# Gathers of the first three tiles paced through the preparation of a DLRM tower; one half of the preparation moved behind the first pairs; index rows made long

## The chip, the cores and the metric

One NeuronCore of a Trainium2 chip runs the kernel. The metric is the device time of one execution in microseconds. The engines are TensorE (PE, its weight loads PEld), VectorE (DVE), ScalarE (ACT), GpSimd (POOL) and SyncE (SP); each works through its own list of instructions and they meet only at semaphores.

## The reference

A batch of 2048 samples has 26 categorical fields and 16 dense values. Each field's id picks a row of 32 numbers from its table. Two layers of a compressed interaction network follow, then three dense layers:

```python
e  = stack([tbl_f[ids[:, f]] for f in range(26)], axis=1)        # 2048 x 26 x 32
x1 = einsum('bik,bjk,hij->bhk', e, e, W1) + b1                   # H = 128
x2 = einsum('bik,bjk,hij->bhk', x1, e, W2) + b2                  # H = 128
z  = concat([x1, x2], axis=1).sum(-1)                            # 2048 x 256
h  = relu(concat([z, dense_ctx], 1) @ W_top1 + b_top1)           # 512
h  = relu(h @ W_top2 + b_top2)                                   # 256
y  = h @ W_top3
```

## The kernel before, in words

Because the sum over the 32 embedding numbers comes last, the kernel never forms x1 or x2. It folds W1 and W2 into one table `v` of third-order coefficients (the preparation) and then, for each of 16 tiles of 128 samples, forms products of pairs of fields, sums their third-order moments and multiplies the moments with `v`.

**Preparation.** PE makes it in numbered jobs; each job fills one PSUM bank of a ring of four, raises the semaphore `prep_full` by one, and ACT empties the bank and raises `prep_out` (lines 692 to 712). There are 4 jobs for the dense inputs, 7 for transposed W2 (L815), 26 that multiply W2 by the symmetric W1 (L822; ACT moves 13 of the results to `moved[0]` in the area `work` and 13 to `moved[1]` in `t_area`, L702), and 21 that make `v`. The constants `AFTER_W2T`, `AFTER_MOVED`, `AFTER_V0`, `AFTER_V1` and `PREPS` are the job numbers 11, 37, 50, 54 and 58. The 21 jobs are one for the constants (L837), four with the cross terms (L839), eight for half c = 0 and eight for half c = 1 (L843 and L845, a pair of matmuls for each of 26 columns in a half). The jobs of half c = 0 need `extra[0]`, those of half c = 1 need `extra[1]` (the waits on `extra_ready`, lines 830 to 833). DVE makes `extra[c]` out of `moved[c]` (lines 514 to 530): thirteen scalings (L518), then thirteen triples of a memset, an add and a copy (L525, L526, L529). Beside that DVE splits the short tables (L490, L494) and the dense layers' weights (L538 to L547) into high and low parts.

**A tile** on PE (`step`, from L961): 16 units of 8 matmuls (L869), the lookups of the ten shortest tables as one-hot matmuls for the next tile (L910, two parts inside the units, ahead of units 3 and 9), the first dense layer of two tiles at every other tile (L933), the second dense layer (L955) and the product with `v` for the tile before (`cin`, L885 and L891). DVE brings the lookups into `emb` (L476), transposes `emb` to `embT` in two halves of 13 fields (L619, each half waits for the gathers of its fields), and forms the pairs in two halves of the groups (`make_pairs`, L635 and L637); between the halves it builds the next tile's one-hot matrix (L460, L465). Then come the packing of moments (L568 to L586) and the low parts of the dense layers. ACT empties the units' banks (L739) and fills a block-diagonal matrix from `embT` (L723).

**Gathers.** POOL issues one indirect DMA for each field and tile (L385): 26 for tile 0, and 16 for every later tile (the ten short tables are looked up on PE from tile 1 on), 266 in all. `emb` has two buffers. Before: tile 0's 26 gathers wait for nothing but the ids; gather j of tile 1 waits until `prep_full` is `AFTER_W2T + 13 + 2j`; gather j of tile t from 2 on waits for the mark number j + 1 that PE raises in `progress` during tile t - 2. The marks of a tile stand at units 1, 4, 6, 8, 10, 12, 14, 15, at the last but one matmul of each part of the lookups, in the second dense layer, and at every sixth of 30 terms of `cin`: 16 in a full tile.

**Indices.** For the one-hot matrix SP loads, for each tile from 1 on, the 10 x 128 ids of the short fields to 125 partitions, all the same (L330): `short_ids` is 10 x 2048, so a partition gets ten rows of 512 bytes. There are 15 such loads; from tile 2 on each waits until DVE has used up the one before (`left_ready`).

## Time and profile before

| | us |
|---|---|
| median of three runs | 595.36 (588.33 to 602.74) |
| the profiled execution | 582.33 |
| its span, first to last instruction | 580.5 |
| PE busy | 514.6 (89%) |
| PEld busy | 498.4 (86%) |
| DVE busy | 452.9 (78%) |
| POOL busy | 369.0 (64%) |
| ACT busy | 256.5 (44%) |

Durations come from the one profiled execution. A row of the timeline gives the start and the busy time of one instruction, or of neighbours of one line merged with their count, and in brackets the idle time of the engine just before it, with what ended that wait. "issue" is a wait for nothing that the profile shows, "remote" a wait whose releaser the profile does not know.

### The profile page before, as it was taken

The numbers are of one execution on the slowest core, as the hardware profiler recorded it, in microseconds if no ns is written. First come the engines' busy times: TensorE is split into PE (matmuls) and PEld (weight loads), VectorE is DVE, ScalarE is ACT, GpSimd is POOL, SyncE is SP. The second block draws the span as 40 slices with busy tenths as digits, with TensorE's granted clock in tenths as the row PEclk, the third lists the DMA queues.
The fourth block names the chain that finished last, engine by engine and source line by source line (L and its number), as shares of the span: only waits on it lengthen the run. The fifth ranks groups of instructions, "written<-read, shape, count | busy, mean of one in ns | idle before, by whom it ended". The sixth has DMA issues, their size and how long they took to land.

```text
span 580.5 us, 13690 instructions
## 1 busy us (share of the span) xinstructions
PE 514.6 (89%) x5314; PEld 498.4 (86%) x5314; DVE 452.9 (78%) x1253; ACT 256.5 (44%) x528; POOL 369.0 (64%) x275
## 2 busy tenths in 40 slices
PE   3953988975999999898999799998999789999997
PEld 3632978974999989798999798998999789999987
DVE  6543995939999999497979886797989963997652
ACT  6621674435463554253535253526353432555501
POOL 5775483667788888677777775485868883750100
PEclk9985989997999999799999988999999797999999
DMA  6540003132221313111212222030304130000000
GB/s 191 162 71 15 6 14 44 19 45 28 38 33 32 41 25 48 15 32 30 33 29 28 36 29 31 8 46 14 44 14 48 20 48 6 8 8 2 1 1 2
DMA packets 30925, 19.58 MB, mean 34 GB/s; under 512 B 5171, under 2 KB 30326, under 8 KB 30761
## 3 DMA queue, kind: packets, MB, share of 16 engines
q1 hardware_dynamic: 22377, 14.73, 10.6%
q0 software_dynamic: 8512, 4.38, 9.9%
q8 instruction: 22, 0.36, 0.3%
q14 instruction: 14, 0.11, 0.1%
HBM read 19.08 MB, written 0.01 MB: 33 GB/s over the span
## 4 chain that ended last, share of the span: by engine, by line
PE 83%; issue 5%; another core or an unknown queue 4%; ACT 3%; DVE 3%; DMA 1%; SPq 0%; ACTq 0%; DVEq 0%
PE psum L869 36%; PE psum L891 18%; PE psum L910 10%; PE psum L955 4%; PE psum L933 4%; PE psum L885 3%; PE psum L822 2%; PE psum L843 2%; PE psum L845 2%; ACT v L710 1%; DVE work L637 1%; DMA t_area<-in_L_rec_W 1%; PE psum L815 1%; ACT diag L723 1%
## 5 line engine op out<-in xcount | busy, mean ns | idle before, releaser
L385 POOL DMA_INDIRECT emb<-in_tbl,idx x266 | 366.3, 1377 | 148.9 <-issue 70.3
L869 PE MATMUL psum<-diag,work 128*109 128x108 f32 x2048 | 224.8, 270 | 26.0 <-issue 15.3
L869 PEld LDWEIGHTS psum<-diag,work 128*109 128x109 f32 x2048 | 216.0, 185 | 29.7 <-issue 18.3
L739 ACT COPY t_area<-psum 109x432 f32<-109x432 f32 x256 | 130.0, 521 | 173.3 <-PE psum L869 144.5
L637 DVE TENSOR_TENSOR work<-embT 128x32 f32<-128x32 f32 (+12 forms) x416 | 129.2, 386 | 0.0
L723 ACT COPY diag<-embT 32x416 f32<-32x416 f32 x128 | 69.9, 546 | 9.2 <-DVE embT L619 7.7
L910 PE MATMUL psum<-table_parts,onehot 125*128 125x96 bf16 x1350 | 66.1, 207 | 8.7 <-issue 6.9
L910 PEld LDWEIGHTS psum<-table_parts,onehot 125*128 125x128 bf16 x1350 | 61.8, 98 | 11.5 <-issue 11.4
L891 PE MATMUL psum<-t_area,v 128*128 128x128 f32 x608 | 70.5, 275 | 0.0
L891 PEld LDWEIGHTS psum<-t_area,v 128*128 128x128 f32 x608 | 69.2, 192 | 0.0
L465 DVE TENSOR_SCALAR onehot<-ids_left 125x1280 bf16<-125x1280 bf16 (+1 forms) x150 | 57.3, 453 | 0.5
L891 PE MATMUL psum<-work,v 124*128 124x128 f32 x384 | 45.5, 275 | 0.0
L891 PEld LDWEIGHTS psum<-work,v 124*128 124x128 f32 x384 | 44.2, 192 | 0.0
L476 DVE TENSOR_REDUCE emb<-psum 128x96 f32<-128x288 f32 (+2 forms) x75 | 22.0, 350 | 27.5 <-remote 20.5
L568 DVE COPY work<-t_area 28x1536 f32<-28x1536 f32 x32 | 31.2, 974 | 9.9 <-ACT t_area L739 9.3
L746 ACT CAST z_hi<-psum 128x128 fp32r<-128x128 f32 x16 | 4.3, 266 | 70.3 <-PE psum L891 70.3
L602 DVE SCALAR_TENSOR_TENSOR h_lo<-psum,h_hi 128x512 fp32r<-128x512 f32 x15 | 10.4, 692 | 26.7 <-ACT h_hi L757 24.9
L619 DVE STREAM_TRANSPOSE embT<-emb 128x416 f32<-128x416 f32 x32 | 28.3, 967 | 2.6 <-DVE emb L476 1.9
L843 PE MATMUL psum<-t_area 128*92 128x128 f32 (+13 forms) x104 | 21.4, 289 | 9.3 <-ACT v L710 9.3
L710 ACT COPY v<-psum 64x128 f32<-64x128 f32 (+17 forms) x56 | 17.8, 342 | 26.2 <-remote 15.6
L580 DVE COPY work<-t_area 13x512 f32<-13x512 f32 (+1 forms) x64 | 26.5, 414 | 0.9
L586 DVE COPY t_area<-t_area 64x1664 f32<-64x1664 f32 (+2 forms) x48 | 26.7, 609 | 0.5
(103 smaller groups left out, 471.3 us busy)
## 6 DMA issues: line engine op xcount, KB each, us to landing
ids_all<-in_short_ids SPq DMA_DIRECT2D x15, 625.0 KB
emb<-in_tbl,idx POOLq DMA_INDIRECT x266
t_area<-in_L_rec_W SPq DMA_DIRECT2D x1, 1664.0 KB
work<-in_W_top SPq DMA_DIRECT2D x2, 512.0 KB
onehot<-in_tbl SPq DMA_DIRECT2D x5, 156.2 KB
onehot<-in_tbl SPq DMA_DIRECT2D x5, 125.0 KB
t_area<-in_L_rec_W SPq DMA_DIRECT2D x1, 338.0 KB, 3.4
idx<-in_ids SPq DMA_DIRECT2D x4, 52.0 KB, 1.9
```

The source lines that it names most:

```text
L385: eng.indirect_dma_start(emb[n][:, f * K:(f + 1) * K], None, tables[f], bass.IndirectOffsetOnAxis(ap=idx[:, t * F + f:t * F + f + 1], axis=0),
L465: last = nc.vector.tensor_scalar(onehot[:, ONEHOT_AT[c]:ONEHOT_AT[c + 1], :], ids_left[:, BY_CHUNK[c]:SHORTS, :], float(c), None, ALU.is_e ...
L568: nc.vector.tensor_copy(into[first:first + UPPER, P28:P28 + N28, :], tsum[upper, n, other_at:other_at + N28, :])
L586: last = nc.vector.tensor_copy(tsum[LOW:2 * LOW, n, dst:dst + count, :], tsum[0:LOW, n, src:src + count, :])
L619: nc.vector.transpose(e[:, :, c * HF:(c + 1) * HF].rearrange("p g m -> p m g"), emb[n][:, c * HF * K:(c + 1) * HF * K].rearrange("p (m k) ...
L637: last = nc.vector.tensor_tensor(pairs[:, half, :, :, tri(r):tri(r) + r + 1], halves[:, g, :, 0:r + 1], halves[:, g, :, r:r + 1].broadcast ...
L723: last = nc.scalar.copy(diag[part, g, q, 0:F], embT[n][part, g, :])
L739: nc.scalar.copy(dst, src).then_inc(t_out, 1)
L843: nc.tensor.matmul(dst, w1p[:, c, 0:rows], w2T[:, m, :], start=True, stop=False)
L869: last = nc.tensor.matmul(dst[:, :, c * TS:(c + 1) * TS], pairs[:, half, g % HALF, c, :], diag[:, g, :, :], start=True, stop=True)
L891: last = nc.tensor.matmul(z_ps[:, NP:2 * NP], v[0:rows, s, :], src[0:rows, slot, :], start=(a == 0), stop=(a == len(terms) - 1))
L910: last = nc.tensor.matmul(rows_ps(part)[:, j * PARTS * K:(j + 1) * PARTS * K], onehot[:, ONEHOT_AT[c] + o - BY_CHUNK[c], :], table_parts[: ...
```

## The change

Four things change. (1) Tile 0's gathers: eight go at once (`EARLY`), thirteen wait for every other one of the 26 W2-by-W1 jobs, five for every other one of the first nine jobs of `v`. Tile 1's wait for jobs 10 to 17 of `v` and then for every other unit of tile 0. Tile 2's wait for the last four jobs and then for marks. (2) From tile 3 on the same marks are used, but six marks later (`AHEAD`): the last gather of tile t waits for the sixth mark of tile t - 1, where it was about the last mark of tile t - 2. (3) DVE makes `extra[1]` between the two halves of tile 0's pairs, where it stood right behind `extra[0]`. (4) `short_ids` is laid out by tile, so that one load of 1280 ids goes to each partition as one row of 5120 bytes.

```diff
+EARLY, AHEAD = 8, 6
...
             def load_ids_all(t):
-                src = short_ids[:, bass.ts(t, NP)].rearrange("(o j) b -> o j b", o=1)
-                eng.dma_start(ids_all[:, :, :], src.broadcast_to([CHUNK, SHORTS, NP])).then_inc(ids_in, 16)
+                eng.dma_start(ids_all[:, :, :].rearrange("p j b -> p (j b)"),
+                              short_ids[bass.ds(t, 1), :].broadcast_to([CHUNK, SHORTS * NP])).then_inc(ids_in, 16)
...
-            def gather(t, paced_by, marks):
+            def gather(t, marks):
 
                 n = t % 2
-                fields = [f for f in range(F) if f not in SHORT or isinstance(t, int) and t == 0]
-                for j, f in enumerate(fields):
-                    mark = marks(j)
-                    if mark > 0 and (j == 0 or mark > marks(j - 1)):
-                        eng.wait_ge(paced_by, mark)
+                fields = [f for f in range(F) if f not in SHORT or t == 0]
+                held = None
+                for f, mark in zip(fields, marks):
+                    if mark is not None and mark != held:
+                        eng.wait_ge(*mark)
                         eng.nop(nofuse=True)
+                        held = mark
                     eng.indirect_dma_start(
...
-            gather(0, prep_full, lambda j: 0)
-            gather(1, prep_full, lambda j: AFTER_W2T + HF + 2 * j)
-            done = 0
+            later = F - SHORTS
+            gather(0, [None] * EARLY + [(prep_full, AFTER_W2T + 2 * k + 1) for k in range(HF)]
+                   + [(prep_full, AFTER_MOVED + 2 * k + 1) for k in range(F - EARLY - HF)])
+            at = AFTER_MOVED + 2 * (F - EARLY - HF)
+            gather(1, [(prep_full, n) for n in range(at, AFTER_V1 + 1)] + [(t_full, u) for u in range(2, UNITS + 1, 2)]
+                   + [(prep_full, AFTER_V1 + 1)] * later)
+            steps = [sum(marks_in(t) for t in range(u)) for u in range(TILES)]
+            first = len(MARK_UNITS)
             for t in range(2, TILES):
                 eng.wait_ge(embT_ready, 2 * (t - 1))
-                marked = marks_in(t - 2)
-                gather(t, progress, lambda j: done + min(j + 1, marked))
-                done += marked
+                lo = first if t == 2 else steps[t - 1] - later + AHEAD
+                hi = steps[t - 1] + AHEAD
+                marks = [(prep_full, n) for n in range(AFTER_V1 + 1, PREPS + 1)] if t == 2 else []
+                count = later - len(marks)
+                lo = max(lo, 0 if t == 2 else steps[t - 2] + AHEAD)
+                marks += [(progress, lo + 1 + k * (hi - lo) // count) for k in range(count)]
+                gather(t, marks)
...
-            for c in range(2):
+            def make_extra(c, own):
+
                 eng.wait_ge(prep_out, AFTER_W2T + HF * (c + 1))
...
-            eng.wait_ge(extra_ready, 2)
+                return own
+
+            own = make_extra(0, own)
+            eng.wait_ge(extra_ready, 1)
             nc.vector.memset(pairs[:, :, :, 0, CONST:FIELD0], 1.0)
...
             transposes(0, 0, 0)
-            make_pairs(0, 0)
-            own = split_tables(1, own)
+            eng.wait_ge(extra_ready, 1)
+            make_pairs(0, 0, lambda: make_extra(1, own))
+            own = split_tables(1, own + 1)
...
-    inputs["short_ids"] = by_tile.transpose(3, 2, 1, 0).reshape(SHORTS, B)
+    inputs["short_ids"] = by_tile.transpose(2, 3, 1, 0).reshape(TILES, SHORTS * NP)
```

The order of POOL's gathers from the first to the third tile, in the kernel before; a row is a gather with the semaphores it waits for, and a count where the next ones read alike:

```order
L385 DMA emb<-in_tbl,idx 128x32 [waits idx_in]
L385 DMA emb<-in_tbl,idx 128x32 x25
L385 DMA emb<-in_tbl,idx 128x32 [waits prep_full] x16
L385 DMA emb<-in_tbl,idx 128x32 [waits embT_ready,progress]
L385 DMA emb<-in_tbl,idx 128x32 [waits progress] x14
L385 DMA emb<-in_tbl,idx 128x32
```

The same stretch of POOL in the changed kernel, where the gather is line 388:

```order
L388 DMA emb<-in_tbl,idx 128x32 [waits idx_in]
L388 DMA emb<-in_tbl,idx 128x32 x7
L388 DMA emb<-in_tbl,idx 128x32 [waits prep_full] x26
L388 DMA emb<-in_tbl,idx 128x32 [waits t_full] x8
L388 DMA emb<-in_tbl,idx 128x32 [waits embT_ready,prep_full]
L388 DMA emb<-in_tbl,idx 128x32 [waits prep_full] x3
L388 DMA emb<-in_tbl,idx 128x32 [waits progress] x12
```

Eighteen gathers of tile 0 now wait for a job of the preparation, eight of tile 1 for units of tile 0, and four of tile 2 for the last jobs; no gather is added or taken away.

On DVE, in the kernel before, the end of `extra[1]` (L526 and L529 on `t_area`) is followed by the weights' split, the packs' memset, and tile 0's transposes and pairs:

```order
L526 TENSOR_TENSOR t_area<-t_area 128x13x13
L529 COPY t_area<-t_area 128x12
L534 MEMSET work 128x32x5 [waits extra_ready]
L535 MEMSET work 128x32x18
L538 CAST top_hi<-work 128x1024 [waits top1_in]
L541 TENSOR_TENSOR top_lo<-work,top_hi 128x1024 [waits dve_own]
L544 CAST top_hi<-work 128x1024 [waits top2_in]
L547 TENSOR_TENSOR top_lo<-work,top_hi 128x1024 [waits dve_own]
L551 MEMSET work 128x2048 [waits top2_ready,top1_ready]
L619 STREAM_TRANSPOSE embT<-emb 128x13x32 [waits gathered0_0,dve_own]
L619 STREAM_TRANSPOSE embT<-emb 128x13x32 [waits gathered0_1]
L635 COPY work<-embT 128x16x13 [waits embT_ready]
```

In the changed kernel the weights' split follows `extra[0]` (its last rows are on `onehot`), and `extra[1]` begins behind the last product of the pairs' first half; first the place where the split now stands, then the place where `extra[1]` begins:

```order
L542 COPY onehot<-work 128x12
L548 MEMSET work 128x32x5 [waits extra_ready]
L549 MEMSET work 128x32x18
L552 CAST top_hi<-work 128x1024 [waits top1_in]
L555 TENSOR_TENSOR top_lo<-work,top_hi 128x1024 [waits dve_own]
L558 CAST top_hi<-work 128x1024 [waits top2_in]
L561 TENSOR_TENSOR top_lo<-work,top_hi 128x1024 [waits dve_own]
L565 MEMSET work 128x2048 [waits top2_ready,top1_ready]
L633 STREAM_TRANSPOSE embT<-emb 128x13x32 [waits gathered0_0,dve_own]
L633 STREAM_TRANSPOSE embT<-emb 128x13x32 [waits gathered0_1]
```

```order
L651 TENSOR_TENSOR work<-embT 128x32x12
L651 TENSOR_TENSOR work<-embT 128x32x13
L531 TENSOR_SCALAR t_area<-t_area 128x26 [waits prep_out]
L531 TENSOR_SCALAR t_area<-t_area 128x25
L531 TENSOR_SCALAR t_area<-t_area 128x24
```

So DVE reaches `extra[1]` only after tile 0's gathers have landed, and PE's half c = 1 of `v` waits for it. On PE, ACT and SP the order is the same in both kernels.

## Rows read from the trace of the kernel before

**Rows 1.** Windows: start:end, length, busy (count) of PE, PEld, DVE, ACT, POOL; PEclk; DMA; GB/s
```profile
33.00:54.70 21.70, 5.90 (x29) 2.96 (x27) 5.82 (x38) 2.59 (x9) 13.52 (x15) 0.63 0.24 40
...
74.30:91.50 17.20, 14.42 (x131) 14.11 (x130) 12.59 (x20) 11.68 (x24) 13.70 (x9) 0.90 0.18 25
...
165.70:534.40 368.70, 348.66 (x3807) 343.34 (x3806) 311.40 (x834) 162.79 (x324) 259.01 (x181) 0.96 0.20 28
```

**Rows 2.** Timeline of POOL, 25 to 51 us: start, busy, engine, line, names [idle before]
```profile
25.70 0.95 POOL L385 DMA_INDIRECT emb<-in_tbl,idx  x1 [0.30 <-issue]
...
49.84 0.94 POOL L385 DMA_INDIRECT emb<-in_tbl,idx  x1 [0.30 <-issue]
```

**Rows 3.** Timeline of DVE, ACT and PE, 26 to 59 us
```profile
26.76 1.28 DVE L518 TENSOR_SCALAR work<-work 128x26 f32<-128x26 f32 x13 [1.48 <-ACT work L702]
...
53.35 0.20 DVE L526 TENSOR_TENSOR t_area<-t_area 128x25 f32<-128x25 f32 x1 [6.86 <-issue]
...
54.09 2.05 ACT L710 COPY v<-psum 13x512 f32<-13x512 f32 x4 [10.15 <-remote]
...
54.72 0.73 PE L843 MATMUL psum<-t_area 128*92 128x128 f32 x2 [9.27 <-ACT v L710]
...
58.38 0.19 DVE L534 MEMSET work<- 128x160 f32 x1
```

**Rows 4.** Groups by line, 0 to 120 us: names, shapes, count | busy, mean ns | idle before
```profile
L518 DVE TENSOR_SCALAR t_area<-t_area 128x26 f32<-128x26 f32 (+12 forms) x13 | 2.5, 206 | 7.5 <-issue 7.4
```

**Rows 5.** Timeline of all engines, 228 to 246 us
```profile
240.06 0.95 POOL L385 DMA_INDIRECT emb<-in_tbl,idx  x1 [0.30 <-issue]
...
242.41 3.81 PE L869 MATMUL psum<-diag,work 128*109 128x108 f32 x19 [0.38 <-issue]
...
242.67 0.94 ACT L739 COPY t_area<-psum 109x432 f32<-109x432 f32 x2 [6.92 <-remote]
```

**Rows 6.** Timeline of PE and POOL, 62 to 75 us
```profile
62.34 0.38 PE L845 MATMUL psum<-ident,onehot 128*91 128x128 f32 x2
...
63.50 0.95 POOL L385 DMA_INDIRECT emb<-in_tbl,idx  x1 [1.09 <-PE psum L845]
...
68.60 0.38 PE L843 MATMUL psum<-t_area 128*92 128x128 f32 x2
...
74.27 2.46 PE L869 MATMUL psum<-diag,work 128*109 128x108 f32 x24
```

**Rows 7.** DMA, 63 to 67 us: GB/s in 40 slices of 0.1 us
```profile
GB/s 0 82 82 0 0 0 0 0 0 0 0 0 0 0 0 0 0 0 0 0 0 61 82 21 0 0 0 0 164 0 0 0 0 0 0 0 0 0 0 0
```

**Rows 8.** Timeline of PE, DVE and POOL, 205 to 226 us
```profile
206.33 4.81 PE L869 MATMUL psum<-diag,work 128*109 128x108 f32 x48
...
209.16 1.77 DVE L619 STREAM_TRANSPOSE embT<-emb 128x416 f32<-128x416 f32 x2 [0.23 <-DVE emb L476]
...
211.24 4.03 DVE L637 TENSOR_TENSOR work<-embT 128x32 f32<-128x32 f32 x13
...
212.44 3.87 POOL L385 DMA_INDIRECT emb<-in_tbl,idx  x1 [0.30 <-issue]
...
216.23 3.81 DVE L465 TENSOR_SCALAR onehot<-ids_left 125x1280 bf16<-125x1280 bf16 x10
...
222.71 2.46 PE L869 MATMUL psum<-diag,work 128*109 128x108 f32 x24
...
225.01 1.19 PE L910 MATMUL psum<-table_parts,onehot 125*128 125x96 bf16 x24
```

**Rows 9.** Windows of PE alone, one tile each: start:end, length, busy (count), PEclk
```profile
412.20:441.30 29.10, 29.10 (x333) 1.00 0.26 30
...
508.40:534.20 25.80, 25.80 (x305) 1.00 0.03 4
```

**Rows 10.** DMA queue of SP's loads, first 85 to 100, then 26 to 30 us: packets, MB, share
```profile
q1 hardware_dynamic: 1172, 0.60, 16.5%
...
q1 hardware_dynamic: 359, 0.46, 32.1%
```

## The prediction
> **What bounds the kernel now.** I read the busy times and the time slices first, then windows by stage, then the timeline of each engine where PE falls idle. PE is busy for 514.6 of 580.5 us, so outside the holes only PE's work counts. One hole is large: from 33.0 to 54.7 us PE works 5.90 of 21.70 us and its clock averages 0.63 [rows 1]. That is the end of the preparation, and the tiles wait for it. The smaller ones are spread over the tiles: PE's steps 3 to 14 take 368.7 us [rows 1], while undisturbed steps take 29.1 us (with the first dense layer) and 25.8 us (without) [rows 9]. Six of each make 329.4 us, so 39 us are lost there, as idle time and as time at the low clock.
>
> The large hole is no lack of work. DVE's first thirteen scalings (L518) take 1.28 us [rows 3]; the second thirteen take 2.5 us of work with 7.5 us of idle between them, "issue", that is, for nothing the profile shows [rows 4]. Then DVE stands for 6.86 us, ACT for 10.15, PE, which needs ACT, for 9.27, and all three go on at 53.35 to 54.72 [rows 3]. POOL is the engine that does not stop: from 25.70 to 50.78 us it issues 20 gathers, 1.25 us apart but for one (0.95 busy, 0.30 between; the first and the last stand in [rows 2]). The others move 2.6 us after its last one. The same picture stands in the tiles: a row of fast gathers ends at 241.01, and PE and ACT, which crept or stood for up to 6.92 us, go on at 242.4 to 242.7 [rows 5]. So I take long rows of gathers without a pause as what holds the others; how, the trace does not say.
>
> **Part 1, the gathers of tiles 0 to 2.** The work is the same, 266 gathers, so the price is in waits. Once the W2-by-W1 jobs are through, POOL runs on in the changed kernel until a gather waits for a job of `v` that PE has not done. Eight gathers go at once, the next thirteen find their jobs done or nearly so, and two more need the first and the third job of `v`. The short pause behind the eighth costs POOL about two places, so the 23rd gather starts where the 25th did: 49.84 less nine spacings of 1.25, at 38.6, and ends at 39.5. The 24th waits for the last cross job. From then on gathers come at least 2 us apart, one for two jobs. If the others are released 1.4 us (as in rows 5) to 2.6 us (as in rows 2 and 3) later, they go on at 40.9 to 42.1. ACT's four copies (2.05 [rows 3]) and a wake-up of 0.3 follow, and half c = 0 of `v` (L843) starts at 43.3 to 44.5, where it was 54.72 [rows 3]. Without any standstill the 5.90 us of PE's work that lie in the hole end at 33.0 + 5.9 = 38.9, so 39 is the early end. The late end is 54.7, no effect at all. I take 43, near the shorter of the two releases: a gain of 11.7 us.
>
> The Trainium skill (Runtime: NRT & Kernel Launch, Instruction fetch mechanics) says that each sequencer streams its instructions with a DMA queue of its own and that this is mostly hidden. By that rule a standstill is not a fetch held up by gathers, pacing them would not end it, and L843 would still start at 54.7; that result is rival B.
>
> **Part 3, `extra[1]` behind the pairs' first half.** This is a new wait on the path. Let S be the start of L843. Half c = 0 has 26 pairs of matmuls. Thirteen end at 62.72, S + 8.0, and the 26th at 68.60, S + 13.9 [rows 3, 6]; at the full clock thirteen take 74.27 - 68.60 = 5.7 us [rows 6]. There PE needs `extra[1]`. Before, it had long been there. Now this chain comes first: the last gather of tile 0 waits for the thirteenth pair (nine jobs), starts 0.8 us later (62.72 to 63.50 [rows 6]), and its data lands until about 65.4 [rows 7], so 2.7 us in all. One transpose, 0.9 (1.77 for two), and the pairs' first half, 4.03 and a copy of 0.27, follow [rows 8], then `extra[1]`: 1.28 for the scalings and 5.0 for the rest (53.35 to 58.38) [rows 3], rounded to 6.2 together. That is S + 8.0 + 2.7 + 0.9 + 4.3 + 6.2 = S + 22.1 against S + 13.9: PE waits 8.2 us, and as long if both are counted at the full clock. Queued behind the transpose on DVE are the pairs, `extra[1]`, the second split of tables and the first one-hot matrix, which has until the end of tile 0's units; the weights' split now lies beside PE's jobs and costs nothing. After such a wait PE runs at its low level: its first thirteen pairs took 8.0 instead of 5.7 after the 9.27 us wait, so 2.3 more, between 0 and 2.3; I take 2.2. Together +10.4.
>
> One thing is given back. The stretch with tile 0's units lasts 17.2 us with PE busy for 14.42 of it and a clock of 0.90 [rows 1], because ACT came late with its copies. Now ACT catches up while PE waits. The wait of 2.8 goes and most of the clock's 1.7: -4.5, between that and 0.
>
> **Part 2, marks six later.** The spacing of gathers stays, one for one mark, so the tiles' fast rows stay too. What changes is when a tile's last gather comes: where now the sixth of the next but one stands. The worst I found starts at 212.44, 6.1 us behind its mark at 206.3; its length of 3.87 comes from standing beside DVE's pairs of that very tile, which would now wait for it. With 1.9 from start to landing (63.50 to 65.4 [rows 6, 7]) the data is there at 214.3; DVE's second transpose stood at 210.0. The delay is 4.3. The first half of pairs then ends at 219.6 instead of 215.3, ahead of PE's next unit at 222.71; the one-hot matrix behind it ends at 224.3 instead of 220.0, ahead of PE's lookups at 225.01, by 0.7 [rows 8]. On the path: 0, and at most 4 over all tiles where that margin is gone.
>
> **Part 4, long index rows.** A load now takes 16 us (1172 of its 1250 packets lie in the 15 us from 85 on, 0.60 MB), and DVE needs its ids a tile later. In rows of 1 to 1.25 KB the same queue moved 0.46 MB in 4 us [rows 10], so a load will be some 6 us long. Nobody waits for it: 0.
>
> The Trainium skill (DMA: Bandwidth & Descriptors, Specifications) calls 512 bytes enough for line rate; by that the load would stay at 16 us and rival A would lose its ground. The rows speak against it: 0.04 MB/us with 512 bytes, 0.115 with longer ones [rows 10].
>
> **Sum.** -11.7 + 10.4 - 4.5 + 0 + 0 = -5.8 us. The profiled execution, 582.3 us, becomes 576.5. It lies 13.0 us below the median of the three runs, 595.36, which themselves scatter over 14 us; on the median's scale I forecast 589.5. The ends: with no standstill at all -15.7 + 8.2 - 4.5 = -12, at 583; with the late release, no relief of ACT and late one-hots -10.2 + 10.4 + 4 = +4, at 599.5. A difference of 2% is about what a measurement of this kernel tells from none.
>
> **Rival A, the tiles' holes go too.** If it is the long index load together with gathers that brings them about, a load of 6 us leaves little. For it: the load that begins when DVE has used the ids at 216 [rows 8] lasts until about 233, and the hole there opens at 236 (242.67 less 6.92 [rows 5]). Against it: the marks keep their spacing, so POOL's fast rows stay. Half of the 39 us gone, with the sum: 595.4 - 5.8 - 19.5 = 570.
>
> **Rival B, the standstill is not the gathers' doing.** Then L843 stays at 54.7 and the new wait is paid in full: +10.4 - 4.5 = +5.9, 601. For it: DVE's scalings at 26.76 ran at full pace inside the same run of gathers [rows 2, 3]. Against it: the release so soon after POOL's last gather, in two places [rows 2, 3, 5].
>
> **Rival C, slower: a tile's last gather comes too late.** By part 2 the one-hot matrix misses PE's lookups once that gather lags its mark by more than 6.1 + 0.7 = 6.8 us. Each us above is a wait of PE in each of 13 tiles, and costs twice that, as in steps 3 to 14, where PE was idle for 20.0 us [rows 1] of the 39 lost. A lag of 7.7 gives 13 x 0.9 x 2 = 23 us: 595.4 - 5.8 + 23 = 613. For it: POOL is busy for 259 of 368.7 us [rows 1], and with 0.30 us between two gathers there is little to catch up with. Against it: the gather beside DVE's pairs [rows 8] would no longer meet them, as they wait for it.
>
> **Chances.** Forecast 0.50, of which 0.06 lies over 2% below; A 0.25; B 0.12; C 0.13. Faster by over 2%: 0.25 + 0.06 = 0.31. Within 2%: 0.44 + 0.12 = 0.56. Slower: 0.13. The forecast alone spans 583 to 599.5; with A's upper part, B and half of the scatter, 572 to 605.
>
> **What would show it.** Right: L843 starts at 39 to 45 us, PE then waits about 8 us for DVE ahead of half c = 1, tile 0's units take about 13 us, the index loads last 5 to 7 us, and steps 3 to 14 still take some 360 to 375 us. Wrong: L843 still at 54 (B), steps 3 to 14 near 350 (A), or PE's L869 waiting for DVE's L637 in most tiles (C).

## The result and the profile after

The changed kernel takes 561.62 us (median of ten runs, 553.91 to 566.72), the kernel before 590.75 us (ten runs, 578.36 to 602.74): ratio 0.9625, interval 0.9546 to 0.9704, so 3.75% or some 22 us faster. The ratio, here and below, compares the fast runs of the two kernels alone, so it can differ from the quotient of the medians of all runs, which lie 29 us apart here. Forecast were 589.5 us and a range down to 572. The profiled execution of the changed kernel, 565.88 us with a span of 564.0, lies at the upper end of its runs, that of the kernel before, 582.33, at the lower end, so the two traces show less than the whole gain.

The table follows the start of a tile's first unit on PE through both profiled executions (the first row of the unit's line in each tile):

| start of | before, us | after, us | difference |
|---|---|---|---|
| half c = 0 of `v` (L843, now L858) | 54.72 | 35.16 | -19.6 |
| tile 0 | 74.3 | 67.2 | -7.1 |
| tile 1 | 111.2 | 100.5 | -10.7 |
| tile 3 | 165.5 | 156.7 | -8.8 |
| tile 15 | 534.2 | 517.7 | -16.5 |
| end of the span | 580.5 | 564.0 | -16.5 |

In these two traces some 11 us come from the preparation and tile 0, 2 of them are lost again in tiles 1 and 2, and nearly 8 us come from the tiles 3 to 14. The windows of the changed kernel, in the columns of [rows 1], are the old hole, tile 0's units, and steps 3 to 14:

```profile
33.00:54.70 21.70, 14.82 (x104) 13.54 (x104) 14.03 (x48) 12.42 (x34) 14.16 (x12) 0.84 0.09 21
67.20:80.80 13.60, 12.93 (x131) 12.48 (x130) 6.87 (x14) 8.87 (x19) 9.27 (x9) 1.00 0.24 58
156.70:517.70 361.00, 344.59 (x3807) 339.03 (x3806) 313.23 (x835) 162.68 (x324) 265.87 (x187) 0.98 0.14 29
```

In the old hole PE now works 14.82 us instead of 5.90. Tile 0's units take 13.6 us at the full clock instead of 17.2 at 0.90. Steps 3 to 14 take 361.0 instead of 368.7 us.

PE's timeline in the preparation shows where half c = 0 and half c = 1 of `v` begin, and tile 0's units:

```profile
35.16 0.74 PE L858 MATMUL psum<-t_area 128*92 128x128 f32 x2 [3.44 <-issue]
...
58.52 0.70 PE L858 MATMUL psum<-t_area 128*92 128x128 f32 x2 [8.48 <-DVE t_area L542]
...
67.22 7.06 PE L884 MATMUL psum<-diag,work 128*109 128x108 f32 x72
```

Of the stops of 9.27 us on PE and 10.15 us on ACT [rows 3] a stop of 3.44 us on PE and one of 3.91 us on ACT are left. The new wait for `extra[1]` is 8.48 us. DVE's timeline shows what it waits for: the second transpose of tile 0 stands until its gathers have landed, and `extra[1]` ends 11 us later.

```profile
47.16 0.97 DVE L633 STREAM_TRANSPOSE embT<-emb 128x416 f32<-128x416 f32 x1 [6.93 <-DMA emb<-in_tbl,idx]
...
58.20 0.17 DVE L542 COPY t_area<-t_area 128x12 f32<-128x12 f32 x1
```

In the tiles the same DVE wait recurs. The page's groups of the changed kernel (busy and mean, then idle time before) show DVE's transposes idle for 36.8 us in all, 34.3 of them for gathers, where the kernel before (second row) had 2.6:

```profile
L633 DVE STREAM_TRANSPOSE embT<-emb 128x416 f32<-128x416 f32 x32 | 30.6, 972 | 36.8 <-DMA emb<-in_tbl,idx 34.3
...
L619 DVE STREAM_TRANSPOSE embT<-emb 128x416 f32<-128x416 f32 x32 | 28.3, 967 | 2.6 <-DVE emb L476 1.9
```

The prediction put such a wait of DVE at nothing. PE's groups by line over steps 3 to 14 show what became of PE's idle time. In the kernel before (units, lookups, first terms of the product with `v`):

```profile
L869 PE MATMUL psum<-diag,work 128*109 128x108 f32 x1536 | 169.2, 270 | 14.3 <-issue 8.3 <-ACT t_area L739 5.7
L910 PE MATMUL psum<-table_parts,onehot 125*128 125x96 bf16 x1080 | 53.4, 207 | 5.5 <-issue 5.3
...
L885 PE MATMUL psum<-work,v 124*128 124x128 f32 x96 | 12.7, 275 | 0.3 <-issue 0.3
```

In the changed kernel (units, product with `v`, lookups, first terms of the product):

```profile
L884 PE MATMUL psum<-diag,work 128*109 128x108 f32 x1537 | 158.7, 261 | 7.0 <-issue 6.1 <-ACT t_area L754 0.5
L906 PE MATMUL psum<-t_area,v 128*128 128x128 f32 x456 | 60.4, 294 | 2.8 <-issue 2.8
L925 PE MATMUL psum<-table_parts,onehot 125*128 125x96 bf16 x1080 | 51.4, 206 | 2.0 <-issue 1.9
...
L900 PE MATMUL psum<-work,v 124*128 124x128 f32 x96 | 13.9, 276 | 4.7 <-issue 4.7
```

So 14.3 us in the units, 5.5 in the lookups and 0.3 in the product have become 7.0, 2.0 and 7.5. One such hole from step 12, on all engines:

```profile
443.73 0.95 POOL L388 DMA_INDIRECT emb<-in_tbl,idx  x1 [0.30 <-issue]
...
448.73 0.94 POOL L388 DMA_INDIRECT emb<-in_tbl,idx  x1 [0.30 <-issue]
...
449.92 0.96 DVE L633 STREAM_TRANSPOSE embT<-emb 128x416 f32<-128x416 f32 x1 [3.47 <-DMA emb<-in_tbl,idx]
...
450.82 0.58 PE L900 MATMUL psum<-work,v 124*128 124x128 f32 x3 [0.68 <-issue]
...
452.26 0.40 PE L900 MATMUL psum<-work,v 124*128 124x128 f32 x2 [0.85 <-issue]
453.00 0.27 PE L900 MATMUL psum<-work,v 124*128 124x128 f32 x1 [0.35 <-issue]
453.71 0.94 ACT L754 COPY t_area<-psum 109x432 f32<-109x432 f32 x2 [3.77 <-remote]
```

POOL issues gathers 1.25 us apart from 443.73 on, as in [rows 5]. From 450 to 454 PE creeps and ACT stands, but PE is in the product by then, not in the units.

### The profile page after: what moved, and what is told of

Its sections match the earlier page's. It is cut to its first block, busy times and chain, and to the rows that moved or that the text cites. A ratio compares the mean times of both kernels' runs of the same rounds, so it can differ in the third digit from the quotient of the medians.

```text
span 564.0 us, 13710 instructions
## 1 busy us (share of the span) xinstructions
PE 509.1 (90%) x5314; PEld 495.5 (88%) x5314; DVE 452.7 (80%) x1253; ACT 256.8 (46%) x528; POOL 364.8 (65%) x275
## 4 chain that ended last, share of the span: by engine, by line
PE 83%; DVE 6%; issue 5%; DMA 2%; another core or an unknown queue 1%; ACT 1%; SPq 0%; POOL 0%; DVEq 0%; ACTq 0%; POOLq 0%
PE psum L884 34%; PE psum L906 20%; PE psum L925 10%; PE psum L970 4%; PE psum L948 4%; PE psum L900 3%; DVE work L651 3%; PE psum L860 2%; PE psum L858 2%; DMA t_area<-in_L_rec_W 1%; PE psum L837 1%; PE psum L943 1%; DVE onehot L477 1%; DVE onehot L542 1%
## 5 line engine op out<-in xcount | busy, mean ns | idle before, releaser
L388 POOL DMA_INDIRECT emb<-in_tbl,idx x266 | 362.1, 1361 | 141.2 <-issue 66.6
L884 PE MATMUL psum<-diag,work 128*109 128x108 f32 x2048 | 213.5, 263 | 17.1 <-DVE work L651 8.1
L884 PEld LDWEIGHTS psum<-diag,work 128*109 128x109 f32 x2048 | 205.2, 178 | 20.0 <-issue 8.7
L906 PE MATMUL psum<-t_area,v 128*128 128x128 f32 x608 | 78.4, 289 | 3.4 <-issue 3.2
L906 PEld LDWEIGHTS psum<-t_area,v 128*128 128x128 f32 x608 | 75.4, 205 | 6.2 <-issue 6.2
L738 ACT COPY diag<-embT 32x416 f32<-32x416 f32 x128 | 69.9, 546 | 10.4 <-DVE embT L633 8.3
L633 DVE STREAM_TRANSPOSE embT<-emb 128x416 f32<-128x416 f32 x32 | 30.6, 972 | 36.8 <-DMA emb<-in_tbl,idx 34.3
L582 DVE COPY work<-t_area 28x1536 f32<-28x1536 f32 x32 | 30.8, 964 | 12.2 <-ACT t_area L754 11.5
L858 PE MATMUL psum<-t_area 128*92 128x128 f32 (+13 forms) x104 | 23.7, 315 | 12.0 <-DVE t_area L542 8.5
L725 ACT COPY v<-psum 64x128 f32<-64x128 f32 (+17 forms) x56 | 17.8, 342 | 24.7 <-PE psum L860 16.9
L858 PEld LDWEIGHTS psum<-t_area 128*92 128x92 f32 (+13 forms) x104 | 15.2, 168 | 14.0 <-issue 13.3
```

The lines of the kernel that those rows point to most:

```text
L388: eng.indirect_dma_start(emb[n][:, f * K:(f + 1) * K], None, tables[f], bass.IndirectOffsetOnAxis(ap=idx[:, t * F + f:t * F + f + 1], axis=0),
L582: nc.vector.tensor_copy(into[first:first + UPPER, P28:P28 + N28, :], tsum[upper, n, other_at:other_at + N28, :])
L633: nc.vector.transpose(e[:, :, c * HF:(c + 1) * HF].rearrange("p g m -> p m g"), emb[n][:, c * HF * K:(c + 1) * HF * K].rearrange("p (m k) ...
L738: last = nc.scalar.copy(diag[part, g, q, 0:F], embT[n][part, g, :])
L858: nc.tensor.matmul(dst, w1p[:, c, 0:rows], w2T[:, m, :], start=True, stop=False)
L884: last = nc.tensor.matmul(dst[:, :, c * TS:(c + 1) * TS], pairs[:, half, g % HALF, c, :], diag[:, g, :, :], start=True, stop=True)
```

## The experiments

All ratios are against the kernel before, run on the same chip in the same session. The column of us has the medians of all runs; the kernel before measured 590.75 beside the changed kernel, and 585.33 to 590.56 beside the others. The numbers of steps 3 to 14 come from each run's profiled execution: the length from the first unit of tile 3 to that of tile 15; PE busy from its window; PE's idle time from its groups by line (units, lookups, product with `v`); "second transpose" is the mean start of DVE's second transpose after PE's first unit of the step, over the six even steps (in the odd ones, which hold the first dense layer, it moves less: 19.3 before, 18.9 to 20.3 in e5, e7, e17 and e18). Each trace is one execution, and they scatter: in e1 and e16, whose times hardly differ from the kernel before, the steps 3 to 14 take 357.6 and 360.2 us, so 10 us between two traces decide nothing by themselves. A dash stands where the comparison gave no interval.

| run | us | ratio | steps 3-14 | PE busy | units | lookups | product | second transpose |
|---|---|---|---|---|---|---|---|---|
| kernel before | 590.75 | | 368.7 | 348.7 | 14.3 | 5.5 | 0.3 | 15.0 |
| changed kernel | 561.62 | 0.9625 (0.9546-0.9704) | 361.0 | 344.6 | 7.0 | 2.0 | 7.5 | 17.8 |
| e1 index rows alone | 585.82 | 0.992 (0.9853-0.9988) | 357.6 | 341.8 | 12.8 | 2.8 | 0.3 | 15.4 |
| e2 index rows undone | 565.57 | 0.9664 (0.9586-0.9742) | 359.6 | 340.5 | 10.2 | 3.0 | 5.9 | 17.8 |
| e3 `extra[1]` back | 559.80 | 0.9552 (0.9486-0.9618) | 364.1 | 345.2 | 8.3 | 4.4 | 6.2 | 17.9 |
| e4 marks back | 589.22 | - | 376.0 | 350.5 | 12.9 | 12.4 | 0.2 | 15.6 |
| e5 marks alone | 567.99 | 0.971 (0.9651-0.977) | 349.3 | 335.7 | 2.3 | 2.4 | 8.8 | 18.2 |
| e6 fields rotated | 591.07 | 1.0183 (1.0024-1.0343) | 376.4 | 351.5 | 16.3 | 8.6 | 0 | 15.0 |
| e7 DVE held, unit 14 | 571.62 | 0.977 (0.971-0.9829) | 352.1 | 339.2 | 1.9 | 3.5 | 7.4 | 18.6 |
| e18 DVE held, unit 12 | 569.44 | 0.9809 (0.9718-0.9899) | 357.1 | 340.0 | 10.4 | 2.5 | 4.3 | 16.5 |
| e11 DVE held, unit 10 | 587.42 | 0.9979 (0.9859-1.0099) | 369.7 | 344.6 | 20.7 | 4.5 | 0 | 14.8 |
| e9 no gathers from tile 3 | 538.34 | 0.9239 (0.9134-0.9344) | 330.1 | 329.7 | 0 | 0.4 | 0 | 13.2 |
| e10 gathers unpaced | 629.99 | - | 401.6 | 360.5 | 23.4 | 17.5 | 0 | 15.4 |
| e13 marks 3 later | 577.01 | - | 364.5 | 345.2 | 14.8 | 4.7 | 0 | 14.8 |
| e16 the same again | 579.22 | 0.9977 (0.9919-1.0035) | 360.2 | 341.2 | 15.0 | 4.1 | 0 | 14.6 |
| e17 marks 6 later again | 564.90 | 0.9651 (0.9516-0.9786) | 351.5 | 340.3 | 7.9 | 1.2 | 2.3 | 17.3 |
| e14 marks 9 later | 569.37 | - | 359.6 | 337.4 | 3.3 | 16.5 | 0 | 22.1 |
| e8 `extra[1]` earlier | 560.41 | 0.9561 (0.9483-0.9639) | 356.9 | 339.3 | 10.3 | 1.3 | 5.9 | 17.6 |
| e12 e8 and DVE held, unit 14 | 558.72 | 0.9552 (0.947-0.9634) | 356.2 | 340.3 | 8.1 | 1.7 | 6.1 | 17.9 |
| e15 e8 with marks 9 later | 560.65 | - | 357.7 | 337.1 | 7.3 | 13.6 | 0.4 | 22.4 |

### Which part of the change is it?

**e1**, the kernel before with part 4 alone:

```diff
-                eng.dma_start(ids_all[:, :, :], src.broadcast_to([CHUNK, SHORTS, NP])).then_inc(ids_in, 16)
+                eng.dma_start(ids_all[:, :, :].rearrange("p j b -> p (j b)"),
+                              short_ids[bass.ds(t, 1), :].broadcast_to([CHUNK, SHORTS * NP])).then_inc(ids_in, 16)
```

> The kernel before with part 4 alone: the ids of a tile go to a partition as one row of 5120 bytes. Theory A (the 16 us index loads beside fast gathers make the tiles' holes; the loads' shortening to 6 us is what the changed kernel gains in the tiles): the time falls by 12 to 20 us, to a ratio of 0.965 to 0.98, and PE's steps 3 to 14 fall from 368.7 to about 350 to 360 us, with L843's start still near 54.7. Rival (the loads lie beside other work and cost nothing, as the prediction had it): ratio 0.995 to 1.005, steps 3 to 14 at 365 to 370 us.

Measured: 0.992, between the two bands and nearer to the rival's. The steps 3 to 14 took 357.6 us in its trace, as theory A had it, but this execution, 577.17 us, lies near the lower end of its runs (575.17 to 595.81). The load did become short, which is what the queue's row shows over 397 to 404 us of the changed kernel (one load is 125 packets and 0.64 MB):

```profile
q1 hardware_dynamic: 126, 0.62, 21.5%
```

**e2**, the changed kernel with that diff reversed:

> The changed kernel with the index loads in ten rows of 512 bytes, as before (part 4 undone). Theory A: the tiles' holes come back, ratio to the kernel before 0.98 to 0.99, steps 3 to 14 near 368 us. Rival (the gain is all in the preparation and in the marks): ratio as the changed kernel's, 0.955 to 0.97.

Measured: 0.9664, against 0.9625 with long rows. The gain stays with the 16 us loads. Theory A, and rival A of the prediction with it, explains about 1%, by e1's interval 0.1 to 1.5%.

**e3**, the changed kernel with part 3 undone:

```diff
             own = make_extra(0, own)
-            eng.wait_ge(extra_ready, 1)
+            own = make_extra(1, own)
+            eng.wait_ge(extra_ready, 2)
...
-            make_pairs(0, 0, lambda: make_extra(1, own))
+            make_pairs(0, 0)
```

> The changed kernel with extra[1] made right behind extra[0] (part 3 undone). If the new wait (8.48 us of PE idle at 50.0 in the changed kernel) and the low clock behind it (about 3 us) are paid in full, the time falls by 9 to 12 us against the changed kernel: ratio to the kernel before 0.942 to 0.947, and tile 0's units start near 57 instead of 67.2. Rival (tile 0's units then wait for something else: the last gathers, ACT's block-diagonal fill, so that only part is won): the units start at 60 or later, and the ratio is 0.95 to 0.96. Second rival: extra[1] beside the fast gathers makes the standstill again, L858 starts later than 40, and nothing is won.

Measured: 0.9552. The first rival holds: tile 0's units start at 61.9, not at 57, and the ratio is within the interval of the changed kernel's. L858 starts at 41.51, past the 40 that the second rival named, but that start varies from trace to trace (36.67 in e2 and 31.70 in e4, whose preparation is the changed kernel's), and the time is not worse. The 8.48 us are not what they look like on PE (see e8).

**e4**, the changed kernel with `AHEAD = 0`:

```diff
-EARLY, AHEAD = 8, 6
+EARLY, AHEAD = 8, 0
```

> The changed kernel with AHEAD = 0: from tile 3 on the gathers wait for the marks they waited for before (part 2 undone). Prediction (the shift costs and gives nothing): ratio as the changed kernel's, 0.955 to 0.97, steps 3 to 14 at 358 to 364 us. Rival (the shift gives the tiles' gain): the steps go back towards 368 us and the ratio to 0.98.

Measured: 589.22 us, the kernel before measured 588.06 beside it. By these medians all the gain is gone. The rival, not the prediction, is right. It undoes somewhat more than part 2: twelve gathers of tile 2 now wait for only seven marks and bunch up, and tiles 1 and 2 take 63.1 us in place of 56.2. In steps 3 to 14 this trace takes 15 us more than the changed kernel's.

**e5**, the kernel before with part 2 alone, from tile 3 on:

```diff
+                lo, hi = max(done + marked - (F - SHORTS) + 6, done if t == 3 else done + 6), done + marked + 6
-                gather(t, progress, lambda j: done + min(j + 1, marked))
+                gather(t, progress, (lambda j: done + min(j + 1, marked)) if t == 2 else
+                       (lambda j: lo + 1 + j * (hi - lo) // (F - SHORTS)))
```

> The kernel before with part 2 alone, from tile 3 on: the last gather of a tile waits for the sixth mark of the next step. Theory M (the later marks, not the index loads, close the tiles' holes): the steps 3 to 14 fall from 368.7 to about 355 to 361 us and the ratio to 0.97 to 0.98, with L843 still near 55. Rival (the shift works only together with the spread first tiles or the long index rows): ratio 0.99 to 1.005.

Measured: 0.971, and 0.9651 when run again as **e17**. Part 2 alone gives 2.9 to 3.5%, most of what the whole change gives.

> The kernel before with the marks six later, once more, on the same chip as the shift by three: 0.965 to 0.977 by both theories.

### Why do six marks help?

A late gather changes two things: which table is read at which place of the step, and when DVE can go on. **e6** takes the first alone, in the kernel before:

```diff
+                if t >= 3:
+                    fields = fields[10:] + fields[:10]
```

> The kernel before with the order of the fields rotated by ten from tile 3 on (fields 20 to 25 first, then 2 to 18), marks as before. So each mark releases nearly the same field as in the changed kernel, but DVE's transposes never wait for a late gather. Theory F (it matters which tables are read in the fast rows: 2, 3, 15, 20 and 22 are the large ones): the holes shrink as in the changed kernel, ratio 0.965 to 0.98. Theory D (it matters that DVE's second transpose and the pairs wait for the late gathers): nothing changes, ratio 0.99 to 1.01.

Measured: 1.0183, with medians of 591.07 against 588.33: no gain, and at most a small loss, a little beyond what theory D had. Theory F falls. **e7** takes the second alone: gathers and marks stay as before, and DVE's second transpose waits for PE's units:

```diff
+                    if c == 1 and not (isinstance(t, int) and t < 3):
+                        eng.wait_ge(t_full, UNITS * t - UNITS + 15)
                     nc.vector.transpose(e[:, :, c * HF:(c + 1) * HF].rearrange("p g m -> p m g"),
```

> The kernel before, gathers and marks as before, but from tile 3 on DVE's second transpose waits until PE has finished unit 14 of the step (the fifteenth), about where the late gathers hold it in the changed kernel. Theory D: the holes shrink as in the changed kernel, ratio 0.965 to 0.985. Theory F: they stay, and the added wait costs something, ratio 0.995 to 1.02.

Measured: 0.977, with medians of 571.62 against 588.33. A wait added to DVE, and nothing else, makes the kernel 2.3% faster. Is it the wait as such, or its place? **e11** has 11 in place of 15, **e18** has 13:

> The kernel before with DVE's second transpose held from tile 3 on as in the run with unit 14, but only until PE has finished unit 10 (the eleventh), at about 12 us of a step. If what helps is that the pairs come late, so that the row falls beside the second dense layer and the product with v, this earlier hold is no later than DVE comes by itself and does little: ratio 0.99 to 1.005, PE's idle time in units and lookups again, not in the product. Rival (any tie of DVE to PE's progress helps): ratio as with unit 14, 0.97 to 0.985.

> The kernel before with DVE's second transpose held until unit 12 is finished (the thirteenth), about 14.6 us of the shorter steps and 18.6 of the longer ones. If the gain comes with the time of the pairs: between the two other holds, 0.982 to 0.995, with part of PE's idle time moved to the product. Rival (any hold past DVE's own time gives all of it): 0.97 to 0.98.

Measured: 0.9979 with unit 10, 0.9809 with unit 12, 0.977 with unit 14; the last two can't be told apart, and 0.9809 lies between what was expected and its rival. So a hold no later than DVE's own time (15.0 us into an even step, 14.8 with this hold) does nothing that shows, and one that makes it 1.5 to 3.6 us later gives the gain. PE's groups by line over steps 3 to 14 differ as follows, first unit 10 (e11):

```profile
L871 PE MATMUL psum<-diag,work 128*109 128x108 f32 x1536 | 163.7, 265 | 20.7 <-ACT t_area L741 13.8 <-issue 6.9
L893 PE MATMUL psum<-t_area,v 128*128 128x128 f32 x456 | 52.9, 275 | 0.0
```

then unit 14 (e7):

```profile
L871 PE MATMUL psum<-diag,work 128*109 128x108 f32 x1536 | 157.0, 260 | 1.9 <-issue 1.5
L893 PE MATMUL psum<-t_area,v 128*128 128x128 f32 x456 | 58.5, 286 | 7.4 <-issue 7.4
```

In the units (L871) PE waits for ACT, which must empty its three banks and is itself held; in the product (L893) it waits for nobody and only creeps. The idle time falls from 25.2 to 12.8 us and PE's work gets 5 us shorter (344.6 to 339.2), since it runs less at the low clock (0.97 to 0.99).

**e13** and **e16** shift the marks by three (the diff of e5 with 3 for 6), **e14** by nine:

> The kernel before with part 2 alone, but three marks later in place of six. By the hold: the last gather then waits for unit 4 of the next step and lands at about 10 to 13 us of it, before DVE comes by itself (13 to 18 us in the run with six), so nothing is held: ratio 0.99 to 1.005, PE's idle time in units and lookups. Rival (each mark of delay helps by itself): half of six, ratio 0.98 to 0.99.

> The kernel before with the marks three later, once more. By the hold alone: 0.99 to 1.005. If a shift helps without a hold: 0.98 to 0.988, about half of the run with six.

> The kernel before with part 2 alone, nine marks later. The last gather waits for unit 14 and lands at about 19 to 23 us of the step, the pairs' first half then ends at 24 to 28, beside the next step's first unit at 26 to 29. By the hold: the holes stay away from the units, but in the shorter steps PE now waits for the pairs: ratio 0.975 to 0.995, worse than six, with PE waits for DVE of 0.5 to 2 us a step. Rival (later is better): ratio below 0.968.

With three, DVE comes when it did (14.8 and 14.6 us), PE's idle time stays in units and lookups, and the ratio is 0.9977, as the hold wants it. The medians were lower both times, though (577.01 against 585.33, 579.22 against 586.94), by 1.3 to 1.4%, which is what the rivals had. So whether a shift gives something without a hold stays open. With nine the time was 569.37 against 585.33, about as with six and not worse as expected: the holes leave the units (3.3 us), but PE now waits for the one-hot matrix in the lookups, as its group and one instance show:

```profile
L912 PE MATMUL psum<-table_parts,onehot 125*128 125x96 bf16 x1080 | 52.5, 210 | 16.5 <-DVE onehot L467 13.1 <-issue 3.4
```

```profile
433.60 3.75 PE L912 MATMUL psum<-table_parts,onehot 125*128 125x96 bf16 x48 [2.02 <-DVE onehot L467]
```

That is rival C's wait, at the place it named, three marks further than the change goes.

### Are the gathers the cause?

**e9**, the kernel before without the gathers of tiles 3 to 15 and without DVE's waits for them, so that 16 fields keep older values there:

```diff
-            for t in range(2, TILES):
+            for t in range(2, 3):
                 eng.wait_ge(embT_ready, 2 * (t - 1))
...
-                    eng.wait_ge(gathered[n][c], rows_in(i, n, c))
+                    if isinstance(t, int) and t < 3:
+                        eng.wait_ge(gathered[n][c], rows_in(i, n, c))
```

> The kernel before without the gathers of tiles 3 to 15 (those 16 fields keep the values of tiles 1 and 2; all other work stays). If the gathers are what holds the engines, the holes of the steps 3 to 14 go: 329 to 334 us instead of 368.7, the ratio 0.92 to 0.94, and PE idle there under 4 us instead of 20. Rival (the holes are of PE's, ACT's and DVE's own making, waits for each other or for instructions): the steps keep 350 us or more, ratio above 0.96.

Measured: 0.9239, and the holes are gone. The window of steps 3 to 14, columns as in [rows 1]:

```profile
157.30:487.40 330.10, 329.73 (x3807) 329.55 (x3807) 307.73 (x836) 164.27 (x324) 0.00 (x0) 1.00 0.10 22
```

PE is idle for 0.4 us of 330.1, and the clock never falls. The 38.6 us between this and 368.7 are the gathers' doing (DVE's transposes had stood for 2.6 us in all in the kernel before, so the waits left out beside them are not what counts), the size that the prediction had taken from undisturbed steps (39) [rows 9].

**e10**, the kernel before with gathers from tile 3 on that wait for their buffer alone:

```diff
-                gather(t, progress, lambda j: done + min(j + 1, marked))
+                gather(t, progress, lambda j: done + min(j + 1, marked) if t == 2 else 0)
```

> The kernel before with the gathers of tiles 3 to 15 waiting only for their buffer (no marks), so that POOL issues up to 16 without a pause in every step. If long rows of gathers make the holes: slower, ratio 1.02 or more, PE idle in the steps 3 to 14 above 25 us, and the holes at the rows. Rival (it matters only where DVE's transposes and pairs stand, not how long the rows are): ratio 0.98 to 1.01.

Measured: 629.99 us against 590.56. A row and its hole in this run's timeline:

```profile
423.11 0.94 POOL L385 DMA_INDIRECT emb<-in_tbl,idx  x1 [0.31 <-issue]
...
426.85 0.94 POOL L385 DMA_INDIRECT emb<-in_tbl,idx  x1 [0.30 <-issue]
...
428.10 4.11 POOL L385 DMA_INDIRECT emb<-in_tbl,idx  x1 [0.30 <-issue]
429.58 1.36 ACT L739 COPY t_area<-psum 109x432 f32<-109x432 f32 x3 [3.83 <-remote]
430.15 4.16 PE L869 MATMUL psum<-diag,work 128*109 128x108 f32 x24 [3.33 <-ACT t_area L739]
```

ACT stands for 3.83 us, PE then waits 3.33 for ACT. I counted the rows of all traces but e9's, from 155 us on: gathers of under 1.0 us, less than 0.45 us apart, and whether PE's gaps from the row's start to 1.5 us behind it add to over 0.3 us. Of 370 rows of one or two gathers 43 have such a gap, of 101 of three 26, of 68 of four 36, of 55 of five and more 51.

### Can both be had?

**e8**, the changed kernel with `extra[1]` ahead of tile 0's transposes, where DVE stood idle for 6.93 us:

```diff
+            own = make_extra(1, own)
             transposes(0, 0, 0)
             eng.wait_ge(extra_ready, 1)
-            make_pairs(0, 0, lambda: make_extra(1, own))
+            make_pairs(0, 0)
```

> The changed kernel with extra[1] made behind the weights' split and ahead of tile 0's transposes, where DVE in the changed kernel stands idle for 6.93 us. If the wait for extra[1] (8.48 us) and the low clock after it (3 us) go and nothing takes their place: 9 to 12 us below the changed kernel, ratio to the kernel before 0.94 to 0.948, tile 0's units at 56 to 59. Rival (tile 0's units wait for the last gathers and ACT instead, or the first tiles' gathers bunch up): ratio 0.95 to 0.96.

Measured: 0.9561 (560.41 us), the rival's band. Tile 0's units start at 59.5 instead of 67.2, but tile 1's at 99.3 instead of 100.5. The window from the one to the other, and PE's units in it:

```profile
59.50:99.30 39.80, 32.90 (x344) 31.04 (x343) 28.70 (x60) 20.20 (x49) 29.57 (x22) 0.96 0.12 26
```

```profile
L885 PE MATMUL psum<-diag,work 128*109 128x108 f32 x128 | 14.6, 279 | 3.9 <-ACT t_area L755 2.8 <-issue 1.1
```

This stretch takes 39.8 us where it took 33.3. PE is idle for 6.9 us of it, and 4.5 of these are waits for ACT's copies, 2.8 in the units and 1.7 in the lookups.

**e12** adds e7's hold to e8, **e15** sets `AHEAD = 9` in e8:

> The changed kernel with extra[1] ahead of tile 0's transposes, and DVE's second transpose held until unit 14 is finished as well. If the hold moves the holes that still lie in the units (10 us in the run with extra[1] ahead) to the product, it gains 3 to 8 us on that run: 553 to 557 us, ratio 0.94 to 0.95. Rival (the late gathers hold DVE long enough already, the hold adds nothing or makes the pairs late): 559 to 563 us, ratio 0.955 to 0.965.

> The changed kernel with extra[1] ahead of tile 0's transposes and the marks nine later. By the hold it is slower than with six (560.4 us): 563 to 570 us, ratio 0.96 to 0.97. Rival (later is better): below 557 us.

Measured: 558.72 us, 0.9552 (0.947 to 0.9634), and 560.65 us. The first is what its rival had, to within 0.3 us; the second is neither the 563 to 570 us that the hold wanted nor the rival's 557. None of the variants (e3, e8, e12) can be told from the changed kernel, whose interval theirs overlap.

## Why the prediction was wrong

**What held.** Gathers hold the other engines, and the more so the longer their rows (e9, e10). The new wait for `extra[1]` was put at 8.2 us and is 8.48; the low clock behind it at 2.2, and PE's thirteen pairs there take 8.7 instead of 5.7, so 3.0; tile 0's units at -4.5, and they are 13.6 instead of 17.2, so -3.6. The index loads are some 6 us long and worth 1% or so (e1). Steps 3 to 14 came out at 361.0 us, within the 360 to 375 that were to show the prediction right, but in an execution at the upper end of its runs; e4 and e5 show that the tiles did change.

**Part 1's term was mis-sized.** L843 was to start at 43, with 39 as the early end; it starts at 35.16, so -11.7 was -19.6. The early end added PE's 5.90 us of work in the hole to the hole's start at 33.0, but the kernel before was being held before 33.0 already: DVE stood for 0.24 to 0.61 us between its instructions from 30.8 us on, and the constants' job (L837, now L852) starts at 28.17 instead of 32.63, so 4.5 of the 19.6 us were won ahead of the hole. (In the row of 20 gathers two spacings were longer than 1.25 us, 1.44 and 1.41, not one; that changes nothing.) Only pauses of POOL were taken as releases; here PE goes on at 35.16 while gathers 1.3 us apart still run, one of them, from 32.82 on, of 1.77 us. The sum for preparation and tile 0, -5.8, measured -10.7 at tile 1's start. How much of this reaches the time is not clear. Part 2 alone has ratios of 0.971 (e5) and 0.9651 (e17), all four parts 0.9625, and the intervals overlap; against the medians of the kernel before beside them, part 2 alone stands at 0.965 and 0.962, all four at 0.951, 7 to 9 us lower. In the traces the gain in steps 3 to 14 is smaller where the first gathers are spread (356.2 to 364.1 us in the five with `AHEAD = 6`) than in e5 and e17 (349.3 and 351.5); whether that is more than their scatter was not settled.

**Part 2's term failed: "The spacing of gathers stays ... On the path: 0, and at most 4".** Its term was 0 to +4 us; it measured -13 to -20. The facts in it were right. POOL's rows stay (those of four and more gathers start 11 to 12 us into a step before, but for one at 29, and 12 to 16 us after), and the margin ahead of PE's lookups held. The step asked only who pays for a later landing and found that nobody on the path does. It did not ask what else moves when DVE is made to wait. DVE's second transpose and the pairs come 1.5 to 3.6 us later in the even steps (15.0 before, 16.5 to 18.6 in e5, e7, e17 and e18), and with that PE loses 11 to 18 us instead of 20 in idle time, less of it in the units where ACT must follow, and fewer us at the low clock (its mean is 0.98 to 1.00 in these four, 0.96 before). This was worth 2.3% in e7, 2.9% in e5 and 3.5% in e17, 13 to 20 us. That a hold alone is enough was shown (e7, with e11 as its control); that the hold is all that the later marks do was not (e13, e16). How later pairs shorten the holes was not: in e5 and e7 the idle time turns up in the product, in e17 and e18 less of it does (2.3 and 4.3 us), most stays in the units, and the total is still smaller than before.

**The rivals.** A's time, 570, came nearest, for a cause that e1 and e2 refute: its price was put on the index loads. B fell with L858 at 35.16. C's wait is real (e14: 13.1 us for the one-hot matrix), but begins beyond six marks, and even at nine the time is not above that of the kernel before.

**Two rules.** The loads went from 16 us [rows 10] to some 6 us with rows of 5120 bytes. The Trainium skill (DMA: Bandwidth & Descriptors, Specifications) calls 512 bytes enough for line rate; for this load the measurement decides against it. The queues' rows at the end show three transfers of instructions in 250 us with holes. The Trainium skill (Runtime: NRT & Kernel Launch, Instruction fetch mechanics) says that each sequencer streams its instructions with a DMA queue of its own and that this is mostly hidden; these rows, with next to no such transfer beside the holes, do not speak against it. What the prediction drew from that rule, that pacing would then leave L843 at 54.7, did not come: it starts at 35.16.

## What to carry to other kernels

A wait that is hidden from the critical path is not therefore free or neutral: it moves everything behind it, and where a shared disturbance comes at a fixed place of the step (here a row of gathers), moving an engine's work past it can be worth more than the wait. Where a disturbance can't be removed, try to let it fall where the bounding engine waits for nobody, as in e5 and e7; e17 and e18 gained about as much with less of it there, so measure the place. Before costing a reorder at 0, leave the suspected work out once (e9): it says at once how much the disturbance is worth in all, here 7.6% of the time.

## What the runs showed of the hardware that was not expected

- A hole need not be a stop: in the timeline of step 12 above PE creeps, with 0.3 to 0.6 us of work and 0.35 to 0.85 us of idle time in turn. Next to no instruction transfers go with it: from 240.8 to 490.9 us of the changed kernel, a stretch with that and more such holes, the instruction queues' only row is

```profile
q14 instruction: 3, 0.02, 0.0%
```

- So nothing in these rows says that PE lacks instructions there. By what path gathers hold PE, ACT and DVE stays open.
- A gather beside DVE's pairs takes 4.11 us instead of 0.94 (e10's rows above), as the 3.87 of [rows 8] did. There it ends a row, and ACT goes on 1.5 us and PE 2.1 us after its start. That it is this which releases them was not tried.
